# The epsilon of two layernorms, added by GpSimd in place of VectorE

**Profiler page.** The page is one execution under the profiler, slowest core; times in us unless marked ns, Lnnn a source line. Parts: engine busy times, 40 slices in busy tenths (PEclk is TensorE's granted clock), DMA queues, the critical chain, the costliest instruction groups (busy, mean ns, idle before and its releaser), DMA issues. The chain is left out here.

```text
span 1041.1 us, 46773 instructions
## 1 busy us (share of the span) xinstructions
PE 973.7 (94%) x13512; PEld 802.2 (77%) x13512; DVE 878.4 (84%) x3979; ACT 835.5 (80%) x2520; POOL 723.2 (69%) x1087
## 2 busy tenths in 40 slices
PE   5989999999999999999999999983599999999995
PEld 4778888888888888888888888872366766766664
DVE  5899999999999999999999999994865565666553
ACT  5888999999999999999999999981477667577561
POOL 6676777777777777777777777762177767677673
PEclk9999999999999999999999999985699999999998
DMA  3999888998889998989889889992222322221212
GB/s 114 166 149 170 167 173 162 173 171 170 167 167 172 172 172 163 173 168 172 169 167 172 168 169 170 173 156 51 51 42 45 60 72 50 60 71 31 62 40 71
DMA packets 457484, 135.15 MB, mean 130 GB/s; under 512 B 434400, under 2 KB 450784, under 8 KB 457440
## 3 DMA queue, kind: packets, MB, share of 16 engines
q1 hardware_dynamic: 456576, 132.44, 66.8%
q10 hardware_dynamic: 864, 2.16, 0.6%
HBM read 16.58 MB, written 4.19 MB: 20 GB/s over the span
## 5 line engine op out<-in xcount | busy, mean ns | idle before, releaser
L446 ACT ACTIVATE probs<-neg,negmax 128x120 f32<-128x120 f32 x1024 | 320.3, 387 | 49.8 <-DVE negmax L475 49.4
L475 DVE CUSTOM_DVE_ANT_0 neg<-bk_s,bias_sb 128x120 f32<-128x120 f32 x1024 | 225.3, 273 | 5.9 <-PE bk_s L607 3.3
L299 POOL CAST parts<-probs 128x480 f16<-128x480 f32 x256 | 151.9, 593 | 96.1 <-ACT probs L446 96.1
L1196 POOL TENSOR_TENSOR hid<-hid_f,hid 128x512 f16<-128x512 f32 x128 | 167.0, 1310 | 65.8 <-ACT hid L1150 65.2
L307 POOL TENSOR_TENSOR parts<-o_sb,parts 128x256 f16<-128x256 f32 x256 | 172.1, 672 | 50.7 <-ACT parts L411 50.3
L607 PE MATMUL bk_s<-qk 64*128 64x120 f32 x2048 | 182.3, 296 | 6.4 <-issue 4.6
L559 DVE TENSOR_TENSOR parts<-probs,parts 128x480 f16<-128x480 f32 x256 | 170.8, 667 | 0.0
L1252 DVE TENSOR_TENSOR hid_f<-bk_u,silu 128x512 f32<-128x512 f32 x128 | 88.4, 690 | 83.7 <-POOL hid L1196 39.8
L607 PEld LDWEIGHTS bk_s<-qk 64*128 64x128 f32 x2048 | 135.7, 187 | 28.5 <-issue 8.6
L403 ACT COPY qk<-bk_a 128x496 f32<-128x496 f32 x256 | 146.6, 573 | 3.0 <-PE bk_a L594 3.0
L650 PE MATMUL bk_o<-v_hi,w_f 120*128 120x65 f16 x1024 | 121.7, 196 | 1.6 <-DMA w_f<-parts 1.6
(11 more groups left out here) (167 smaller groups left out, 3452.7 us busy)
## 6 DMA issues: line engine op xcount, KB each, us to landing
y_all<-y SPq DMA_DIRECT2D x128, 64.0 KB, 2.0
wst<-ffn_w SPq DMA_DIRECT2D x64, 96.0 KB, 2.5
w_f<-parts SPq DMA_TRANSPOSE x260, 3.7
x_sb<-x SPq DMA_DIRECT2D x64, 64.0 KB, 2.3
out<-x_sb SPq DMA_DIRECT2D x16, 256.0 KB, 2.2
ctx_f<-ctx_t SPq DMA_DIRECT2D x64, 60.0 KB, 2.4
w_f<-wqkv_t ACTq DMA_DIRECT2D x3, 512.0 KB, 5.4
wp_sb<-wp_t ACTq DMA_DIRECT2D x1, 512.0 KB, 6.2
```

What stands on the lines that cost most here:

```text
L299: pool.tensor_copy(p_parts[g][:, 0, :, 0:K], probs[g % 2][:, :, :]).then_inc(p_hi_ready, 1)
L446: e = nc.scalar.activation(probs[g % 2][:, i, :], neg[g % 2][:, i, :], ACT.Exp, bias=negmax[g % 2][:, i:i + 1], scale=-1.0)
L475: r = nc.vector.tensor_tensor_reduce(out=neg[g % 2][:, i, :], in0=bk_s[i % 2][:, (i // 2) * K:(i // 2 + 1) * K], in1=bias_sb[:, :], scale= ...
L1196: nc.gpsimd.tensor_tensor(hid[1][par][:, ic, :], hid_f[ic % 2][:, :], hid[0][par][:, ic, :], ALU.subtract).then_inc(hid_lo_ready, 1)
```

**Timings so far.**

| what | before |
|---|---|
| median of three runs (lowest to highest) | 1042.19 us (1038.77 to 1042.43) |
| span of the profiled execution | 1041.1 us |
| busy share: PE, DVE, ACT, POOL | 94%, 84%, 80%, 69% |
| vpe, L526 on DVE: count, median | 69, 168 ns |
| rstd, L322 on POOL: count, median | 69, 1093 ns |
| xn, L497 on DVE: median; xn2, L546: median | 660 ns; 356 ns |
| POOL's wait for vpe before rstd, 100 to 650 us | 23.2 us in 52 waits, longest 0.7 |
| memset of vpe, L277 on POOL | 101 ns |
| xn_hi cast, L343 on POOL, at 410.16 us | 0.29 us, xn_lo starts at 410.60 |
| ctx_hi cast, 128x120, L329 on POOL | 0.28 us |

**Reference program.**

```python
def _layernorm(x, axis=-1, eps=1e-05):
    m = jnp.mean(x, axis=axis, keepdims=True)
    v = jnp.var(x, axis=axis, keepdims=True)
    return (x - m) / jnp.sqrt(v + eps)
...
    x = x + _L0_xattn_ref(_layernorm(x, axis=-1), ctx_1024, ctx_1024, fside_1x1xSxS2_0, ...)
    x = x + _L0_ffn_ref(_layernorm(x, axis=-1), L0_ffn_gate_w, ...)
```

**Modification.** The addition moves from VectorE's group 0 to GpSimd, in front of the power. The waits for the variances and for the previous power move with it; the power still waits for `vpe_ready`, now raised by GpSimd itself.

```diff
@@ GpSimd, slot(t, par)
                 lower_o(t, 0)
 
+                pool.wait_ge(stats_ready, t + 2)
+                if some(t + 1):
+                    pool.wait_ge(rstd_ready, t + 1)
+                alone(pool)
+                pool.tensor_scalar(vpe[:, :], mv[:, :, 1], EPS, None, ALU.add).then_inc(vpe_ready, 1)
                 pool.wait_ge(vpe_ready, t + 2)
                 alone(pool)
@@ VectorE, step(t, par, g)
-                if g == 0:
-
-                    dve.wait_ge(stats_ready, t + 2)
-                    if some(t + 1):
-                        dve.wait_ge(rstd_ready, t + 1)
-                    alone(dve)
-                    nc.vector.tensor_scalar(vpe[:, :], mv[:, :, 1], EPS, None, ALU.add).then_inc(vpe_ready, 1)
```

**Predicted.** VectorE was taken to bound the loop: 0.10 us less per slot, over 64 slots plus filling and draining, gave about 6.5 us (0.6%), some of which TensorE might swallow. Forecast 1036.5 us, 1030 to 1043 for eight in ten.

**After the run.** The edit hardly moved the run time (-0.29%).

| what | before | after |
|---|---|---|
| median of ten runs (lowest to highest) | 1039.96 us (1037.72 to 1042.43) | 1037.05 us (1035.40 to 1037.92) |
| ratio to before, 95% interval | | 0.9971 (0.9959 to 0.9983) |
| span of the profiled execution | 1041.1 us | 1034.2 us |
| vpe: engine, median | DVE, 168 ns | POOL, 221 ns |
| rstd on POOL, median | 1093 ns | 977 ns |

The kernel is 2.9 us faster, 0.29%. The two profiled executions lie 6.9 us apart, more than the medians: the one of before was long among the executions of its kernel, and a second profile of the kernel before has a span of 1040.2 us. Of the 6.9 us, 2.3 come ahead of the ninth power, while the pipeline fills (it starts at 89.08 us before and at 86.75 us after), and 4.2 in the 54 slots behind it.

A forecast was written before the change was run, and what follows sets the result against it.

The forecast's parts named there:

- three classes: Whole kernel's time: faster by over 0.5% at 0.50, within 0.5% at 0.38, slower at 0.12.
- VectorE sets the pace: Attention loop, 100 to 650 us: VectorE busy 548.40 of 550.00 us, its instructions end to end in a 10.6 us slot.
- 0.10 us per slot on the engine that bounds, about 6.5 us: VectorE, v_lo to o_sb: 0.41 us with the addition, 0.31 without; over 64 slots plus filling and draining, 0.6%.
- GpSimd absorbs the addition: GpSimd, 408.09 us busy and waiting for probabilities each slot, takes up the rest; rstd comes at the old time or earlier.
- 0.25 to 0.43 us estimated: GpSimd ahead of the power: 0.10 to 0.28 us for the addition, 0.15 us until the power sees it.
- an equal wait: GpSimd's power sat idle for VectorE's result, 0.45 us on average, which the addition on GpSimd would replace.
- TensorE may swallow some of the gain: TensorE, 544.23 us busy with overlapping matmul records, is close behind VectorE and may take some gain; no size given.
- The named way to a slower kernel: xn, held by rstd: GpSimd's addition and semaphore exceed the wait by 0.2 us, half reaching VectorE: 1048.5 us; slower 0.12.

**Why the prediction was right in direction and twice too large.**

It forecast 1036.5 us, a gain of 5.7 us on the three-run median of 1042.19 us, and the kernel came to 1037.05 us, 2.9 us below the kernel before with ten runs of each. The range of 1030 to 1043 us held it, but the likeliest of its three classes, faster by over 0.5%, was not the one that came: 0.29% is within 0.5%. That the forecast time is only 0.6 us off is in part luck: over ten runs the kernel before has 1039.96 us, 2.2 us below the median that the forecast started from, and this made up for most of the 2.8 us by which the gain was too large.

**The main cause.** In each slot VectorE and GpSimd hold each other up on the way from the variances to xn, and the moved addition gains only what it moves this handshake forward, less what it adds on GpSimd. GpSimd's power comes just behind VectorE's subtraction of the probabilities (128x480, both inputs in SBUF) and ends 0.55 to 0.58 us after it, whatever its own start. Two casts follow on GpSimd, and VectorE's xn, a float32 operation from SBUF to SBUF, ends 0.08 us after the second of them: it takes 0.58 to 0.67 us in a slot, where it takes 0.34 if the cast is nearly or wholly over. So the path runs from the variances over VectorE's subtraction, the power and the casts to xn. The rest of the slot, from the end of xn to the next aggregation of the variances, did not change: 7.48 and 7.64 us in the two slots of a loop turn, in both kernels.

In one slot of each trace, the subtraction without the addition starts 0.93 us after the aggregation (402.57 less 401.64) and not 1.06 (407.25 less 406.19): 0.13 us sooner. From the subtraction's start to xn's end it takes 2.08 us (404.65 less 402.57) where it took 2.05. Over the slots from 100 to 650 us the first stretch became 0.13 and 0.10 us shorter in the two slots of a loop turn, the second 0.04 us longer in both, and the mean slot is 10.53 us for 10.61 (10.60 in a second profile). Of the 0.04 us, 0.03 is the power, which ends 0.58 us behind the subtraction in place of 0.55. It is longer by as much where nothing holds it: 0.72 us behind an addition on GpSimd, 0.69 us in the kernel before and in one with no addition. Why it is, no run took apart.

**What shows it.** One addition of 0.16 us put back on VectorE ahead of the subtraction, with GpSimd's kept, brought 1033.94 us; the same instructions with the addition behind the subtraction took 1038.74 us. In the first, 26 of 52 powers came in ahead of the subtraction and lasted about 0.72 us, and in those slots xn was not held; in the second, none. A second addition on GpSimd ahead of the power moved the time by 0.6 us, within the noise, since the late power's end follows the subtraction's anyway. The changed kernel itself shows it in the other slot of a loop turn: there the power starts 0.17 us later after the aggregation than it did before the change (1.12 for 0.95 us) and yet ends 0.07 us sooner (2.09 for 2.16). That VectorE holds up the power is read from these fixed ends; no run took the two engines' SBUF accesses apart.

The Trainium skill, page "SBUF — State Buffer", section "Who interferes with whom", has a rule that fits these holds: a VectorE instruction with two SBUF inputs contends with a GpSimd instruction that reads SBUF, one that runs in a two-port mode contends with GpSimd too, and the one that issues first has the shared pair of ports for the whole instruction while the other is blocked. The traces agree for the power and for xn: the power lasts 0.72 us ahead of the subtraction and 0.97 to 1.21 us behind it, xn 0.34 us free and 0.58 to 0.70 us beside the cast. That xn, with one SBUF tile as its input, ran in a two-port mode is shown by no run here. On two points the measurement is otherwise, and it decides. A power that comes first does not block the subtraction, which lasts 0.64 to 0.67 us behind an early power as ahead of a late one. And a power that started 0.02 us ahead of the subtraction still lasted 1.21 us, where one that started 0.04 us ahead was free.

**Point by point.**

- "VectorE sets the pace" was half right. Its records fill the loop (548.40 of 550 us before, 547.97 after), but 0.3 us of xn in each slot is held time that the profile counts as busy. A busy share does not tell the two apart.
- The step that failed is the term "0.10 us per slot on the engine that bounds, about 6.5 us". As time taken off VectorE it was about right: in the mean slot the subtraction starts 0.11 us sooner after the aggregation. Of the 0.13 us in the slot read above, 0.07 lie between the starts of v_lo and o_sb, VectorE's instructions on either side of the old addition (0.34 us now, 0.41 before), and the rest ahead of v_lo. But the saving was counted in full as the slot's gain, and the path crosses to GpSimd and back, where 0.04 us of it were lost. The mean slot gained 0.07 to 0.08 us in the traces, 4.2 us in 54 slots, and the medians 2.9 us, which is 0.045 us in 64 slots. Why the medians show less than the traces was not settled. One part that differs between executions is the filling of the pipeline: the ninth power starts at 85.3 to 89.4 us in the eight profiles, and both of the kernel before are at the late end (89.1 and 89.4).
- Part of VectorE's saving turns into a wait in front of group 1's scores: the distance from the subtraction to the next instruction, `neg`, grew from 0.57 to 0.67 us in that slot, and xn's hold shrank (0.59 us for 0.67). That wait is slack, not the cause: with one of the output projection's three products left out, 0.44 us of TensorE's work per slot, it was mostly gone, xn was held longer (median 699 ns for 606), and the kernel took 1035.43 us, 1.6 us less, with overlapping intervals.
- GpSimd absorbs the addition: right. The addition and its semaphore took 0.22 and 0.28 us, 0.50 together and more than the 0.25 to 0.43 us estimated; rstd still came sooner, because the power's end follows the subtraction's, and not because the addition replaced an equal wait.
- TensorE may swallow some of the gain: this is the next limit and not yet the one here, and it shows as waiting. With the epsilon left out altogether no xn is held, yet the kernel takes 1033.88 us and 10.50 us per slot, and the waits of TensorE's weight loads and matmuls for transposed tiles grow from 7.2 to 21.1 us between 100 and 650 us.
- The named way to a slower kernel, xn held by rstd, named the right instruction and the wrong holder: rstd had ended 0.18 us before xn started in the slot before the change and 0.26 us in the slot after it, and xn ended with the cast.

**What to carry to other kernels.**

When one operation takes twice as long at one place as its twin at another, compare its end with the ends of the other engine's instructions before trusting it as work: an end that keeps its distance (here 0.08 us behind a GpSimd cast, 0.55 to 0.58 us behind a VectorE subtraction) points to a hold, which a run that changes the order can test. On VectorE and GpSimd side by side, the order in which two instructions arrive can be worth more than their lengths: 0.1 us of extra work per slot at the right place gained 3.1 us here, and the same work one instruction later left the time at 1038.74 us, no better than without it. A saving on such a path should be priced from hold to hold, not by the removed instruction.

**What the runs showed that was not expected.**

The length of GpSimd's power on a 128x2 tile is set by VectorE: 0.69 us in each of 52 slots where it starts well ahead of the subtraction, 0.82 to 1.23 us where it starts beside or behind it. The subtraction, 0.64 to 0.67 us in all these slots, does not show who came first. A float32 operation of VectorE on 128x128 took 0.34 us free and 0.66 us beside a GpSimd cast of 0.58 us, with no idle time shown in the profile in either case.
